# Two-layer graph attention kernel: opening, the last batch's score stage and the closing chain rearranged

## The chip, the cores and the metric

The kernel runs on the 8 cores of one Trainium2 chip. Each core works alone on two of the sixteen batches, and no core talks to another. The metric is the device time of the slowest core in microseconds. Engine names in the profile: PE is TensorE (PEld its weight loads), DVE is VectorE, ACT is ScalarE, POOL is GpSimd, SP is SyncE, from which most DMAs are issued.

## The reference

Inputs of one batch are x (1024 rows of 256), adj (1024 x 1024, holding 0 and 1, symmetric), four gate vectors, a bias, and the weights of the second layer. With adj holding only 0 and 1, the first layer needs one gate only.

```python
# layer 0, then x = layernorm(x + ...)
e0 = leaky(einsum('bid,bjd->bij', h * a0[:, 0], h))        # 1024 x 1024, symmetric
alpha = sigmoid(where(adj == 1, e0, neg_inf))              # the score stage computes this
out0 = einsum('bij,bjd->bid', alpha, h) + bias
# layer 1, again x = layernorm(x + ...); H = 4 heads, F = 64
Wh = (X @ W).reshape(B, N, H, F)
e = leaky_relu(e_src[:, :, None, :] + e_dst[:, None, :, :], 0.2)
alpha = softmax(where(A > 0, e, -1e9), axis=2)
out1 = elu(einsum('bijh,bjhf->bihf', alpha, Wh))
```

The kernel also carries a slow general path in case that inputs are out of range. A flag, worked out from a few range checks along the way (`seen`, `worst`, `limit`), decides at the end whether it runs. In these runs it doesn't.

## The kernel before

One instruction stream per engine is written out by hand, and semaphores tie the streams together. The order in the code is the order on the engine. `RT` is 8 row tiles of 128, `KT` 2, `H` 4, `F` 64, `B` 2 batches on a core. `over_batches` runs, on every engine, `prepare(0, ...)`, then `main(b, prepare_next, finish_last)` for each batch: pieces of the next batch's preparation and of the last batch's finish are slotted into `main` by number.

One batch goes through these stages.

- **Score stage.** Scores are symmetric, so tile t computes only the columns from t*128 on. Per tile: PE `score(t)` into PSUM; ACT `squash(t)` (two Tanh); DVE `leak(t)` (max of both); ACT `high_alpha(t)` (float16 high part of alpha+1, and in later batches a second instruction that writes alpha+1 back in place); POOL `split_alpha(t)` (float16 low part, semaphore `alpha_ready`); DVE `mask_own(t)` (times the edge matrix); PE `turn(t)` transposes the masked-out mirror part; DVE `mask_turned(t)` masks it; PE `add_up(t)` multiplies with x (24 matmuls and one for the bias); DVE `take_sum(t)` takes the sum out of its PSUM bank (semaphore `sum_taken`; `add_up(t+2)` uses the same bank and waits for it), then statistics, and `normalise`. In the last batch `take_sum` also does row tile t of the first batch's output (`add_last`, `stats_last`, `gather_last`).
- **Edges.** `build_edge(t)` on DVE or `late_edge(t)` on ACT turn adjacency tile t into float16. `LATE_EDGES` is tiles 4 to 7, done on ACT. In batch 0 the adjacency comes in column halves, and ACT does the far halves too (`far_edge`).
- **Checks.** ACT's `check_adj(t)` and `check_x` run over the inputs for the range flag. Nothing waits for them but the flag, a scratch tile and the next batch's loads.
- **Value stage.** `turn_x1(t)` on PE, `x1_part(t)` on ACT (high part), `split_x1(t)` on DVE (low part), `value(t)` on PE, `take_values(t)` on ACT.
- **Attention.** 32 steps n = 8h + t: ACT `lift`, DVE `make_step`, PE 16 groups of matmuls. DVE also prepares the next head's weights and takes finished heads out (`take_head`, `invert`).
- **Closing.** Head by head: divide by the softmax sum (`invert`), Exp and Relu, add x1; then mean and variance of each row (`bn_stats` on halves of 128 columns, `bn_aggr`), `scale_closing` on POOL (a `pow` of -0.5), shift on DVE, and the last scaling of eight row tiles shared between DVE and ACT, each pair of tiles followed by one store.

The names in the profile are those of the memory: `values` holds `alpha_parts` (high and low part of alpha+1) in the score stage, `weights` the masked weights, later the steps; `prod_full` is `attended`, the heads' sums; `x_parts` covers `x1_parts` too; `x_rows` names x1 as well; `x_cols` holds Exp results in the closing.

## Time and profile before

| what | value |
|---|---|
| three timed runs | 242.31, 242.42, 242.49 us; median 242.42 |
| the profiled execution's own time | 242.2 us |
| its span on the slowest core (core 3) | 240.4 us |
| spans of the 8 cores | 239.1 to 240.4 us |
| granted TensorE clock, mean of each core | 0.957 to 0.970 |
| busy share PE, DVE, ACT, POOL | 85%, 82%, 77%, 26% |
| share of the chain that ended last: PE, DVE, ACT | 35%, 18%, 17% |

No engine is idle for long, and none is busy throughout: which of them is waited for changes from stage to stage. On the time axis of the profiled execution, batch 0's score stage lasts to about 56 us, its values to 64, its attention to 121; the last batch's score stage to about 160, its values to 169, its attention to 222, and the closing chain to 234. The stretch from there to 240.4 holds the landing of the last stores and the flag's branches.

### The profile page before, as it was taken

What the parts mean: (1) busy time and instruction counts of PE and PEld (TensorE: products, weight loads), DVE (VectorE), ACT (ScalarE), POOL (GpSimd) and SP (SyncE); (2) the same over time, 40 slices, a digit from 0 to 9 for tenths busy, and PEclk for the clock granted to TensorE, in tenths of its full rate; (3) what the DMA queues carried; (4) which work ended last, traced back from release to release, by engine and by line L of the source; (5) the groups of instructions that cost most, each with busy time, mean ns of one, the idle gap of its engine ahead of it and who ended that gap; (6) DMA issues with size and microseconds to landing.
All of it is one profiled execution on the core that took longest, in us unless ns stands there. A gap on an engine that the chain in (4) does not pass through costs nothing.

```text
span 240.4 us, 7307 instructions; the slowest of 8 cores (239.1 to 240.4 us)
## 1 busy us (share of the span) xinstructions
PE 204.1 (85%) x3006; PEld 177.7 (74%) x3006; DVE 197.9 (82%) x457; ACT 184.0 (77%) x280; POOL 62.0 (26%) x90
## 2 busy tenths in 40 slices
PE   8696989998989899979979869997999999799000
PEld 8253779996659799979857649886789999799000
DVE  1896689978699999999977599986599999989870
ACT  2779999795569998958899975977589999791130
POOL 2323356474000000000073785634000022220040
PEclk9997999999999999999999979999999999999855
DMA  6999204103992000003000000010200000000023
GB/s 141 297 305 315 85 1 131 47 4 97 329 292 74 3 3 3 3 3 90 5 0 3 0 0 3 0 61 30 87 5 1 3 3 5 0 4 5 0 77 106
DMA packets 7522, 15.76 MB, mean 66 GB/s; under 512 B 795, under 2 KB 3132, under 8 KB 7228
## 3 DMA queue, kind: packets, MB, share of 16 engines
q1 hardware_dynamic: 7340, 15.24, 20.5%
q8 instruction: 25, 0.41, 0.7%
q14 instruction: 13, 0.11, 0.2%
q10 hardware_dynamic: 144, 0.00, 0.0%
HBM read 13.15 MB, written 2.10 MB: 63 GB/s over the span
## 4 chain that ended last, share of the span: by engine, by line
PE 35%; DVE 18%; ACT 17%; issue 12%; DVEq 7%; ACTq 3%; DMA 3%; POOL 2%; POOLq 1%; SPq 0%
PE ps L1012 13%; PE ps L1123 9%; ACT alpha L815 6%; PE ps L1039 3%; DVE weights L1422 3%; PE ps L1127 3%; DMA x_cols<-in_xT_halves 3%; PE ps L972 2%; DVEq L1521 2%; ACT ps L639 1%; ACT alpha L638 1%; ACT edge L665 1%; PE ps L1026 1%; DVE alpha L1231 1%; ACTq L718 1%
## 5 line engine op out<-in xcount | busy, mean ns | idle before, releaser
L1123 PE MATMUL ps<-step_rhs,weights 128*128 128x130 f16 x1024 | 82.6, 219 | 3.8 <-DVE weights L1422 3.6
L1123 PEld LDWEIGHTS ps<-step_rhs,weights 128*128 128x128 f16 x1024 | 63.6, 97 | 5.0 <-DVE weights L1422 2.4
L815 ACT ACTIVATE alpha<-weights,dst_steep 128x1024 bf16<-128x1024 f32 x58 | 62.7, 1138 | 5.9 <-DVE weights L1422 5.1
L1127 PE MATMUL ps<-edge_rhs,edge 128*128 128x65 f16 x768 | 67.1, 193 | 0.0
L1127 PEld LDWEIGHTS ps<-edge_rhs,edge 128*128 128x128 f16 x768 | 58.9, 97 | 0.0
L1012 PE MATMUL ps<-x_parts,weights 128*128 128x256 f16 x384 | 46.1, 279 | 2.5 <-DVE x_rows L1308 2.5
L1012 PEld LDWEIGHTS ps<-x_parts,weights 128*128 128x128 f16 x384 | 37.9, 100 | 7.6 <-issue 2.8
L510 POOL TENSOR_TENSOR values<-alpha,values 128x896 f16<-128x896 f32 (+7 forms) x15 | 19.0, 1268 | 84.4 <-ACT alpha L653 70.8
L1422 DVE TENSOR_TENSOR weights<-alpha,edge 128x1024 f16<-128x1024 bf16 x58 | 39.6, 708 | 0.6 <-ACT alpha L815 0.6
L716 ACT ACTIVATE step_rhs<-adj_cols,minus_one 128x1024 f16<-128x1024 int32 x15 | 17.1, 1140 | 0.4
L1243 DVE TENSOR_TENSOR weights<-values,edge 128x2048 f16<-128x2048 f16 (+7 forms) x16 | 12.9, 807 | 3.2 <-POOL values L510 2.1
L972 PE MATMUL ps<-cols_hi,gated_hi 128*128 128x512 f16 (+3 forms) x44 | 11.1, 336 | 4.1 <-ACT gated_hi L681 2.1
L1231 DVE TENSOR_TENSOR alpha<-alpha,ps 128x896 f32<-128x896 f32 (+7 forms) x15 | 10.8, 718 | 3.9 <-ACT ps L639 3.8
L573 POOL TENSOR_TENSOR prod_full<-prod_full,inv_sum 128x512 f32<-128x512 f32 x3 | 3.9, 1302 | 34.0 <-DVE inv_sum L1550 34.0
L638 ACT ACTIVATE alpha<-ps 128x896 f32<-128x896 f32 (+7 forms) x15 | 9.2, 612 | 4.3 <-PE ps L972 2.6
L1039 PE MATMUL ps<-W_hi,x_parts 128*128 128x264 f16 x64 | 12.0, 276 | 0.0
L972 PE MATMUL ps<-cols_hi,gated_lo 128*128 128x512 f16 (+3 forms) x44 | 11.1, 337 | 0.6 <-DVE gated_lo L1249 0.6
L972 PE MATMUL ps<-cols_lo,gated_hi 128*128 128x512 f16 (+3 forms) x44 | 11.1, 337 | 0.0
L991 PE MATMUL ps<-ident_half,values 128*128 128x128 f16 x112 | 8.6, 219 | 3.0 <-POOL values L510 2.9
L1298 DVE TENSOR_TENSOR weights<-ps,edge 128x1792 f16<-128x1792 f16 (+6 forms) x14 | 9.5, 681 | 1.4 <-PE ps L991 1.4
L518 POOL TENSOR_TENSOR rstd<-var,minus_half 128x1 f32<-128x1 f32 x16 | 10.0, 627 | 2.3
L991 PEld LDWEIGHTS ps<-ident_half,values 128*128 128x128 f16 x112 | 6.9, 98 | 4.9 <-POOL values L510 4.3
(190 smaller groups left out, 384.9 us busy)
## 6 DMA issues: line engine op xcount, KB each, us to landing
adj_cols<-in_adjT SPq DMA_DIRECT2D x9, 512.0 KB, 9.7
adj_cols<-in_adjT_halves SPq DMA_DIRECT2D x6, 512.0 KB, 12.3
x_cols<-in_xT_halves SPq DMA_DIRECT2D x4, 512.0 KB, 5.1
x_rows<-in_x_tiles SPq DMA_DIRECT2D x2, 1024.0 KB, 11.3
out<-prod_leak SPq DMA_DIRECT2D x2, 512.0 KB, 3.3
out<-x_rows SPq DMA_DIRECT2D x4, 256.0 KB, 2.6
adj_cols<-in_adjT_halves SPq DMA_DIRECT2D x2, 256.0 KB, 10.7
W_ext<-in_W SPq DMA_DIRECT2D x1, 256.0 KB, 13.4
```

Source lines behind the costliest of these rows:

```text
L510: nc.gpsimd.tensor_tensor(alpha_parts[:, t % 2, 1, 0:width], alpha[:, t % 2, 0:width], alpha_parts[:, t % 2, 0, 0:width], ALU.subtract).th ...
L716: nc.scalar.activation(unused[:, 0:N], adj_cols[:, t, :], ACT.Relu, bias=minus_one[:], accum_out=seen[:, t:t + 1]).then_inc(adj_checked, 1)
L815: nc.scalar.activation(above[:, k % RING, :], src_all[:, h, :], ACT.Relu, bias=dst_steep[:, t, h:h + 1], scale=STEEP).then_inc(above_ready, 1)
L972: last = nc.tensor.matmul(dst, lhs[:, c, own], rhs[:, c, cut], start=(n == 0), stop=(n == len(terms) - 1))
L991: last = nc.tensor.transpose(turned_parts(t)[:, part, j * P:(j + 1) * P], alpha_parts[:, t % 2, part, (j + 1) * P:(j + 2) * P], ident_half[:])
L1012: nc.tensor.matmul(total, weight_parts[:, w, j, t * P:(t + 1) * P], x_parts[:, r, j, :], start=(n == 0), stop=False)
L1039: last = nc.tensor.matmul(ps[:, 4 + t % 2, 0:DX], cols[:, t, c, :], w[:, c, :], start=(n == 0), stop=(n == len(terms) - 1))
L1123: last = nc.tensor.matmul(bank[:, at:at + 2 * F1], step[:, n % STEPS, own], step_rhs[:, part, j, h, :], start=(h >= 1 and i % 3 == 0 and j ...
L1127: last = nc.tensor.matmul(bank[:, at + F1:at + 2 * F1], edge[:, j, own], edge_rhs[:, part, j, h, :], start=False, stop=(j == RT - 1 and pa ...
L1231: last = nc.vector.tensor_tensor(own, own, score_banks(t)[:, 0:width], ALU.max)
L1243: last = nc.vector.tensor_tensor(weight_parts[:, :, t, t * P:N], alpha_parts[:, t % 2, :, 0:width], edge[:, t:t + 1, t * P:N].to_broadcast ...
L1422: nc.vector.tensor_tensor(step[:, n % STEPS, :], above[:, k % RING, :], edge[:, n % RT, :], ALU.min).then_inc(step_ready, 1)
```

## The change

1. **Opening (batch 0).** VectorE builds the near halves of edge tiles 1 to 6 (before: 1 to 3), and the far halves of tiles 1 to 3 (`build_far`, semaphore `far_built`); ScalarE keeps near tile 7 and far tiles 4 to 7. `leak(1)` moves ahead of `mask_own(0)`. ScalarE copies the low parts of x before `high_alpha(1)`, no longer after. PE's `score(3)` waits for the first instruction of `leak(1)` (`first_banks_free`).
2. **W's norms.** `square_norms` makes two columns in place of 256, and VectorE's `reduce_max` over them is as narrow.
3. **x's low part for the next batch.** `split_next_x`: one instruction of 2048 columns behind step 23 becomes four of 512 behind steps 24 to 27.
4. **Last batch's score stage.** The low part of tile 0 moves from GpSimd to VectorE (`low_first`, ahead of `take_head(3)`), and ScalarE's second instruction for tile 0 goes. VectorE builds edge tiles 4 and 5, behind `mask_own(0)` and ahead of `invert`. The sum's way out of PSUM (`free_sum`) is parted from the rest of `take_sum` and comes ahead of the next `leak`. ScalarE's `check_adj(0)` to `(3)` at tiles 4 to 7 become `check_adj(0)` and `(1)` at tiles 6 and 7; the others follow behind tile 7, now four in place of two.
5. **Closing.** Head 2 is inverted inside the attention loop and then scaled by ScalarE row tile by row tile (`grow_late`, eight Relu and eight Exp of 64 columns with a scale from memory). Statistics are cut at 192 and 64 columns. The root is a Sqrt on ScalarE and a reciprocal on VectorE (`take_roots`, `invert_roots`). ScalarE scales tiles 1, 2, 3, 6, 7 (before: 2, 3, 6, 7), VectorE 0, 4, 5, and ScalarE issues the last store itself. The check on the least sum becomes one maximum over the inverses.

The core of the diff:

```diff
+
+        def late_edges_of(b):
+            return LATE_EDGES[2:] if later(b) else LATE_EDGES[-1:]
...
+                if later(b) and t == 0:
+                    nc.scalar.activation(high, own, ACT.Identity, bias=ones[:, 0:1]).then_inc(alpha_high, 1)
+                elif later(b):
                     nc.scalar.activation(high, own, ACT.Identity, bias=ones[:, 0:1])
                     nc.scalar.activation(own, own, ACT.Identity, bias=ones[:, 0:1]).then_inc(alpha_high, 1)
...
-                        for t in LATE_EDGES:
+                        for t in late_edges_of(b):
                             late_edge(b, t)
-                        far_edge(1)
                     if later(b):
...
                 for t in range(2, RT):
-                    high_alpha(b, t - 1)
                     if b == 0 and t == 2:
                         copy_x_low(0)
                         copy_x_low(1)
+                    high_alpha(b, t - 1)
...
-                    if b == 0 and t in (2, 3):
-                        for far in range(2, 5) if t == 2 else range(5, RT):
+                    if b == 0 and t in (3, 4):
+                        for far in range(FAR_BY_VECTOR + 1, 6) if t == 3 else range(6, RT):
...
                     elif closing(b):
-                        check_adj(t - 4)
+                        if t >= 6:
+                            check_adj(t - 6)
...
-                for t in range(RT - 4, RT - 2):
+                for t in range(2 if closing(b) else RT - 4, RT - 2):
...
+                def grow_late():
+                    act.wait_ge(late_inverted, 1)
+                    for t in range(RT):
+                        last = nc.scalar.activation(closing_out[:, t, H - 2, :], attended[:, t, H - 2, 0:F], ACT.Relu,
+                                                    scale=inv_sum[:, t, H - 2:H - 1])
+                    last.then_inc(late_relu, 1)
+                    for t in range(RT):
+                        last = nc.scalar.activation(closing_exp[:, t, H - 2, :], attended[:, t, H - 2, 0:F], ACT.Exp,
+                                                    scale=inv_sum[:, t, H - 2:H - 1])
+                    last.then_inc(closing_grown, 1)
...
+            def take_roots(half):
+                cut = slice(half * RT // 2, (half + 1) * RT // 2)
+                act.wait_ge(closing_var, half + 1)
+                nc.scalar.activation(root1[:, cut], moments1[:, cut, 1], ACT.Sqrt, bias=eps[:, 0:1]).then_inc(closing_root, 1)
+
...
+            def close():
+                nc.scalar.activation(root1[:, 0:1], eps[:, 0:1], ACT.Sqrt)
+                act.drain()
+                take_roots(0)
+                normalise_closing(0, range(1, RT // 4))
+                normalise_closing(0, range(RT // 4, RT // 2))
+                take_roots(1)
+                normalise_closing(1, range(3 * RT // 4, RT))
+                act.drain()
+                act.dma_start(out[B - 1].rearrange("(t p) d -> p t d", p=P)[:, 3 * RT // 4:RT, :], x_rows[:, 3 * RT // 4:RT, :]
+                              ).then_inc(stored, 16)
 
...
+            def build_far(t):
+                dve.wait_ge(far_adj_in[group_of(t)], 16)
+                nc.vector.tensor_scalar(edge[:, t, HN:N], adj_cols[:, t, HN:N], 1.0, None, ALU.is_equal).then_inc(far_built, 1)
...
+            def low_first(b):
+                dve.wait_ge(alpha_high, b * RT + 1)
+                nc.vector.scalar_tensor_tensor(alpha_parts[:, 0, 1, :], alpha[:, 0, :], 1.0, alpha_parts[:, 0, 0, :], ALU.add, ALU.subtract
+                                               ).then_inc(first_low, 1)
...
-                    add_last(t)
+                def free_sum(t):
+                    finish_last(("added", t))
                     if t == 0:
                         dve.wait_ge(x_rows_in, b * 16 + 16)
...
+                if b == 0:
+                    build_far(1)
+                    leak(b, 1)
                 mask_own(b, 0)
+                if later(b):
+                    for t in LATE_EDGES:
+                        if t not in late_edges_of(b):
+                            build_edge(b, t)
                 if b == 0:
-                    leak(b, 1)
                     mask_turned(0)
                 finish_last(("invert", H - 1))
                 for s in range(1, RT + 2):
...
                         mask_turned(s - 1)
                     if b == 0 and s == 1:
                         mask_own(b, 1)
+                    if s >= 3 and later(b):
+                        free_sum(s - 3)
+                    if b == 0 and s + 1 <= FAR_BY_VECTOR:
+                        build_far(s + 1)
                     if s + 1 < RT:
                         leak(b, s + 1)
                     if s < RT and (s > 1 or later(b)):
...
-                def split_next_x():
-                    nc.vector.tensor_tensor(x_parts[:, 1], x_rows[:], x_parts[:, 0], ALU.subtract).then_inc(x_split, 1)
+                def split_next_x(piece):
+                    cut = slice(piece * RT // 4, (piece + 1) * RT // 4)
+                    last = nc.vector.tensor_tensor(x_parts[:, 1, cut], x_rows[:, cut], x_parts[:, 0, cut], ALU.subtract)
+                    if piece == 3:
+                        last.then_inc(x_split, 1)
...
+            def finish_late():
+                own = closing_out[:, :, H - 2, :]
+                dve.wait_ge(late_relu, 1)
+                nc.vector.tensor_tensor(own, own, x1_by_head[:, :, H - 2, :], ALU.add)
+                dve.wait_ge(closing_grown, H - 1)
+                dve.drain()
+                nc.vector.scalar_tensor_tensor(own, closing_exp[:, :, H - 2, :], 1.0, own, ALU.min, ALU.add)
...
+            def invert_roots(half):
+                cut = slice(half * RT // 2, (half + 1) * RT // 2)
+                dve.wait_ge(closing_root, half + 1)
+                nc.vector.reciprocal(rstd1[:, cut], root1[:, cut])
+                dve.drain()
+                nc.vector.scalar_tensor_tensor(shift1[:, cut], moments1[:, cut, 0], -1.0, rstd1[:, cut], ALU.mult, ALU.mult
+                                               ).then_inc(closing_shift, 1)
...
             def close():
                 finish_closing(H - 1)
-                nc.vector.tensor_reduce(least[:], attended[:, :, :, F], AX_XY, ALU.min)
-                dve.drain()
-                note_least()
+                nc.vector.tensor_reduce(worst[:, CHECK_AT[9]:CHECKS], inv_sum[:], AX_XY, ALU.max)
+                dve.drain()
                 for half in range(2):
-                    rows = range(half * RT // 2, (half + 1) * RT // 2)
-                    for t in rows:
-                        nc.vector.bn_stats(closing_stats[:, t, 1, :], x_rows[:, t, D // 2:D])
-                    dve.drain()
-                    for t in rows:
-                        last = nc.vector.bn_aggr(moments1[:, t, :], closing_stats[:, t].rearrange("p k s -> p (k s)"))
-                    last.then_inc(closing_var, 1)
+                    for t in range(half * RT // 2, (half + 1) * RT // 2):
+                        nc.vector.bn_stats(closing_stats[:, t, 1, :], x_rows[:, t, (H - 1) * F:D])
                     if half == 0:
                         nc.vector.tensor_tensor(limit[:], worst[:], limit[:], ALU.is_gt)
+                        dve.drain()
+                        gather(0)
                 nc.vector.reduce_max(beyond[:], limit[:], AX_X).then_inc(beyond_ready, 1)
-                for half in range(2):
-                    dve.wait_ge(closing_rstd, half + 1)
-                    first, middle, end = half * RT // 2, half * RT // 2 + RT // 4, (half + 1) * RT // 2
-                    cut = slice(middle, end)
-                    nc.vector.scalar_tensor_tensor(shift1[:, cut], moments1[:, cut, 0], -1.0, rstd1[:, cut], ALU.mult, ALU.mult
-                                                   ).then_inc(closing_shift, 1)
-                    for t in range(first, middle):
-                        nc.vector.tensor_scalar(x_rows[:, t, :], x_rows[:, t, :], moments1[:, t, 0:1], rstd1[:, t:t + 1],
-                                                ALU.subtract, ALU.mult).then_inc(closing_low_ready, 1)
+                invert_roots(0)
+                gather(1)
+                normalise_rows(BY_VECTOR[0])
+                invert_roots(1)
+                normalise_rows(BY_VECTOR[1])
 
             constants()
             over_batches(prepare, 4, main, finish)
```

Order on DVE from the last lookups of batch 0's attention to the first tiles of the last batch's score stage (L1208 is `build_edge`, L1231 `leak`, L1476 and L1479 `take_head(3)`, L1243 `mask_own(0)`, L1548 and L1550 `invert`, L1298 `mask_turned(0)`), before:

```order
L1208 TENSOR_SCALAR edge<-adj_cols 128x1024 x4
L1231 TENSOR_TENSOR alpha<-alpha,ps 128x1024
L1231 TENSOR_TENSOR alpha<-alpha,ps 128x896
L1476 TENSOR_TENSOR boosted<-ps,exp_src 128x390
L1476 TENSOR_TENSOR boosted<-ps,exp_src 128x130
L1479 TENSOR_TENSOR prod_full<-boosted,ps 128x6x65
L1479 TENSOR_TENSOR prod_full<-boosted,ps 128x2x65
L1243 TENSOR_TENSOR weights<-values,edge 128x2x1024
L1548 TENSOR_SCALAR inv_sum<-prod_full 128x8
L1550 RECIPROCAL inv_sum<-inv_sum 128x8
L1298 TENSOR_TENSOR weights<-ps,edge 128x2x7x128
```

and with the change (L1256 `build_edge`, L1283 `leak`, L1294 `low_first`, L1559 and L1562 `take_head(3)`, L1305 `mask_own(0)`, L1629 and L1631 `invert`, L1362 `mask_turned(0)`):

```order
L1256 TENSOR_SCALAR edge<-adj_cols 128x1024 x4
L1283 TENSOR_TENSOR alpha<-alpha,ps 128x1024
L1283 TENSOR_TENSOR alpha<-alpha,ps 128x896
L1294 SCALAR_TENSOR_TENSOR values<-alpha,values 128x1024
L1559 TENSOR_TENSOR boosted<-ps,exp_src 128x390
L1559 TENSOR_TENSOR boosted<-ps,exp_src 128x130
L1562 TENSOR_TENSOR prod_full<-boosted,ps 128x6x65
L1562 TENSOR_TENSOR prod_full<-boosted,ps 128x2x65
L1305 TENSOR_TENSOR weights<-values,edge 128x2x1024
L1256 TENSOR_SCALAR edge<-adj_cols 128x1024 x2
L1629 TENSOR_SCALAR inv_sum<-prod_full 128x8
L1631 RECIPROCAL inv_sum<-inv_sum 128x8
L1362 TENSOR_TENSOR weights<-ps,edge 128x2x7x128
```

`low_first` stands ahead of `take_head(3)`, and two edge tiles stand between `mask_own(0)` and `invert`.

Order on ACT at tiles 6 and 7 of the last batch's score stage and behind them (L638, L639 `squash`; L652, L653 `high_alpha`; L716 `check_adj`; L705 `check_x`; L759 `x1_part`; L873 the first batch's output), before:

```order
L716 ACTIVATE step_rhs,seen<-adj_cols,minus_one 128x1024
L652 ACTIVATE values<-alpha,ones 128x256
L653 ACTIVATE alpha<-alpha,ones 128x256
L638 ACTIVATE alpha<-ps 128x128
L639 ACTIVATE ps<-ps 128x128
L652 ACTIVATE values<-alpha,ones 128x128
L653 ACTIVATE alpha<-alpha,ones 128x128
L716 ACTIVATE step_rhs,seen<-adj_cols,minus_one 128x1024 x3
L705 ACTIVATE step_rhs,seen<-x_cols 128x2048
L759 ACTIVATE x_parts<-ps 128x256 x2
L873 ACTIVATE prod_leak<-prod_leak,shift,rstd 128x256 x4
```

and with the change (L650, L651; L666, L667; L729; L718; L773; L914):

```order
L729 ACTIVATE step_rhs,seen<-adj_cols,minus_one 128x1024
L666 ACTIVATE values<-alpha,ones 128x256
L667 ACTIVATE alpha<-alpha,ones 128x256
L650 ACTIVATE alpha<-ps 128x128
L651 ACTIVATE ps<-ps 128x128
L666 ACTIVATE values<-alpha,ones 128x128
L667 ACTIVATE alpha<-alpha,ones 128x128
L729 ACTIVATE step_rhs,seen<-adj_cols,minus_one 128x1024 x5
L718 ACTIVATE step_rhs,seen<-x_cols 128x2048
L773 ACTIVATE x_parts<-ps 128x256 x2
L914 ACTIVATE prod_leak<-prod_leak,shift,rstd 128x256 x4
```

Behind `high_alpha(7)` there are now five instructions of `check_adj` ahead of `check_x` and `x1_part(0)`, before there were three.

Order on ACT at the end, before (L815 `lift`, L797 Exp, L859 the last scaling):

```order
L815 ACTIVATE alpha<-weights,dst_steep 128x1024 x6
L797 ACTIVATE x_cols<-prod_full 128x8x64
L800 ACTIVATE prod_full<-prod_full 128x8x64
L815 ACTIVATE alpha<-weights,dst_steep 128x1024 x4
L797 ACTIVATE x_cols<-prod_full 128x8x64 x2
L859 ACTIVATE x_rows<-x_rows,shift,rstd 128x256 x4
```

and with the change (L841 `lift`; L809, L813 `grow_late`; L823 Exp of head 3; L883 the root; L888 the last scaling):

```order
L826 ACTIVATE prod_full<-prod_full 128x8x64
L841 ACTIVATE alpha<-weights,dst_steep 128x1024 x4
L809 ACTIVATE x_rows<-prod_full,inv_sum 128x64 x8
L813 ACTIVATE x_cols<-prod_full,inv_sum 128x64 x8
L823 ACTIVATE x_cols<-prod_full 128x8x64
L892 ACT_TABLE_LOAD
L892 ACTIVATE root<-eps 128x1
L883 ACTIVATE root<-moments,eps 128x4
L888 ACTIVATE x_rows<-x_rows,shift,rstd 128x256 x3
L883 ACTIVATE root<-moments,eps 128x4
L888 ACTIVATE x_rows<-x_rows,shift,rstd 128x256 x2
L900 DMA out<-x_rows 128x2x256
```

Sixteen short instructions and a table load are new on ACT, and the root stands between two lots of scaling.

## Rows read from the trace of the kernel before

**Rows 1.** Instructions in order of time, opening: start us, us, engine, line, operation, [idle before]

```profile
16.69 1.09 DVE L1208 TENSOR_SCALAR edge<-adj_cols 128x512 f16<-128x512 int32 x3
...
21.81 1.03 PE L972 MATMUL ps<-cols_hi,gated_hi 128*128 128x512 f16 x2 [2.01 <-DVE alpha L1234]
...
35.68 2.78 PE L1012 MATMUL ps<-x_parts,weights 128*128 128x256 f16 x24 [0.55 <-DVE x_rows L1308]
```

**Rows 2.** The same, end of batch 0's score stage, VectorE and GpSimd

```profile
53.05 0.41 DVE L1188 TENSOR_REDUCE worst<-ps 128x1 f32<-128x256 f32 x1
...
53.96 2.03 DVE L1195 SCALAR_TENSOR_TENSOR W_lo<-W_ext,W_hi 128x16 f16<-128x16 f32 x1
...
53.83 2.13 POOL L469 TENSOR_TENSOR cols_lo<-x_cols,cols_hi 128x1024 f16<-128x1024 f32 x1
```

**Rows 3.** The same, start of the last batch, VectorE and GpSimd

```profile
104.94 2.28 DVE L1460 TENSOR_TENSOR x_parts<-x_rows,x_parts 128x2048 f16<-128x2048 f32 x1
...
115.17 2.50 DVE L1208 TENSOR_SCALAR edge<-adj_cols 128x1024 f16<-128x1024 int32 x4
...
121.66 0.76 DVE L1476 TENSOR_TENSOR boosted<-ps,exp_src 128x390 f32<-128x390 f32 x2 [1.76 <-PE ps L1127]
...
123.42 1.23 DVE L1243 TENSOR_TENSOR weights<-values,edge 128x2048 f16<-128x2048 f16 x1 [0.16 <-POOL values L510]
...
124.72 1.71 DVE L1548 TENSOR_SCALAR inv_sum<-prod_full 128x8 f32<-128x8 f32 x1
...
123.91 2.49 POOL L510 TENSOR_TENSOR values<-alpha,values 128x896 f16<-128x896 f32 x1 [0.68 <-ACT alpha L653]
```

**Rows 4.** The same, last batch's score stage, ScalarE

```profile
120.92 1.04 ACT L665 ACTIVATE edge<-adj_cols 128x1024 f16<-128x1024 int32 x1
...
128.00 1.89 ACT L866 ACTIVATE x_parts<-prod_full 128x2048 f32<-128x2048 f32 x1
...
150.49 1.13 ACT L716 ACTIVATE step_rhs<-adj_cols,minus_one 128x1024 f16<-128x1024 int32 x1
...
154.44 1.91 ACT L705 ACTIVATE step_rhs<-x_cols 128x2048 f16<-128x2048 f32 x1
...
157.64 0.66 ACT L759 ACTIVATE x_parts<-ps 128x256 f16<-128x256 f32 x2 [1.20 <-PE ps L1026]
...
161.47 0.38 ACT L759 ACTIVATE x_parts<-ps 128x256 f16<-128x256 f32 x1
```

**Rows 5.** The same stage, VectorE and PE

```profile
137.15 0.69 DVE L1231 TENSOR_TENSOR alpha<-alpha,ps 128x512 f32<-128x512 f32 x1 [1.97 <-ACT ps L639]
...
137.75 1.69 DVE L1243 TENSOR_TENSOR weights<-values,edge 128x1280 f16<-128x1280 f16 x1
...
149.57 0.28 DVE L1231 TENSOR_TENSOR alpha<-alpha,ps 128x128 f32<-128x128 f32 x1
...
140.25 4.45 PE L1012 MATMUL ps<-x_parts,weights 128*128 128x256 f16 x24 [1.96 <-DVE x_rows L1308]
```

**Rows 6.** The closing chain, with two short ScalarE instructions and the table load

```profile
216.22 1.89 DVE L1422 TENSOR_TENSOR weights<-alpha,edge 128x1024 f16<-128x1024 bf16 x3
...
221.66 1.65 DVE L1538 BATCH_NORM_STATS2 closing_stats<-x_rows 128x6 f32<-128x128 f32 x8
...
223.45 0.76 DVE L1476 TENSOR_TENSOR boosted<-ps,exp_src 128x390 f32<-128x390 f32 x2
...
230.20 1.02 POOL L565 TENSOR_TENSOR rstd<-var,minus_half 128x4 f32<-128x4 f32 x1
...
232.84 1.09 ACT L859 ACTIVATE x_rows<-x_rows,shift,rstd 128x256 f32<-128x256 f32 x2 [0.30 <-DVE shift L1631]
...
172.93 0.32 ACT L830 ACTIVATE exp_leak<-dst_rel,log_scale 128x32 f32<-128x32 f32 x1 [0.30 <-DVE src_rel L1488]
...
173.16 0.31 ACT L831 ACTIVATE exp_full<-dst_rel,log_scale 128x32 f32<-128x32 f32 x1
...
2.61 1.28 ACT L681 ACT_TABLE_LOAD   x1 [2.61 <-DVE gate L1161]
```

147 lines of the change are left out of this document (88 added, 59 removed).

## The prediction

> **What bounds the kernel now.** I read the chain of waits first. PE holds a third of it, VectorE and ScalarE a sixth each, so no engine bounds it throughout; each edit has to be priced in its own stage. Then I read every engine in order of time around each edit.
>
> Opening: PE waits 2.01 us for VectorE at 21.81 and another 0.55 at 35.68 [rows 1]. At 21.81 two 512-column matmuls take 1.03 us where the same pair elsewhere takes 0.6: the granted clock is at the lower of its two levels after that wait. From 35.68 on PE runs without gaps.
>
> End of batch 0's score stage: a VectorE instruction on 16 columns (L1195) takes 2.03 us. It started 0.13 us behind a GpSimd subtraction of 2.13 us and ended with it [rows 2].
>
> Last batch, score stage. VectorE is busy from 104.94 to 119.90, idles 1.76 us until PE's attention ends, then takes out head 3, masks tile 0, and is held up again: a TENSOR_SCALAR of 8 columns at 124.72 takes 1.71, until GpSimd's L510 ends at 126.40 [rows 3]. ScalarE's Exp of the last output starts at 128.00 [rows 4], and ScalarE then works without a break until the scores of tile 4, for which VectorE waits 1.97 until 137.15 [rows 5]. Only then, behind leak(4), mask_own(3) and the add of the old output, comes the instruction that frees the sum bank; PE has waited 1.96 for it and runs 24 matmuls in 4.45 us, against 2.78 in [rows 1]: the clock fell again [rows 5]. That looks like PE's stage. But VectorE has no gap worth naming from 137.15 to leak(7) at 149.57, and ScalarE follows it with three checks and check_x, to wait only 1.20 us before x1_part(0) at 157.64 [rows 4]. So VectorE, and behind it ScalarE, are as tight as PE.
>
> Closing: VectorE reaches take_head(3) at 223.45, directly behind eight bn_stats [rows 6]. From there to the last scaling's end (232.84 + 1.09 = 233.93) are 10.48 us of one chain.
>
> **The change part by part.**
>
> *Opening.* VectorE gets three near edges and three far ones, each 1.09/3 = 0.36 us [rows 1], in all 2.2 us, ahead of work that PE waits for; ScalarE is relieved and brings tile 2's scores some 1.5 us earlier. leak(1) ahead of mask_own(0) lets score(3) start at about 21.4 in place of 21.81, but mask_turned(0) ends some 1.5 us later. Carried through to the free bank, which PE waits for at 35.68, I get 35.5. Bounds: all of PE's 2.01 and 0.55 goes, and the slow clock's 1.5 with it: -2.5 at most, I take -1 as the reachable end; the six edges add up at the front: +0.6. I take **-0.15**, since VectorE is the waited-for engine in both rows.
>
> *W's norms.* The maximum over 256 columns takes 0.41 [rows 2], over two about 0.14. So L1195 would start at 53.69 in place of 53.96, ahead of GpSimd's 53.83. Then it takes 0.2 and PE's next transposes come 0.7 sooner. It can as well fail (0), if GpSimd starts first. I take **-0.7**.
>
> *x's low part.* 2.28 us becomes four of about 0.6 [rows 3]. PE's attention ends about 1.5 earlier (it stalled behind the long one), but VectorE has the same work and reaches 115.17 at best unchanged, +0.2 likely. PE's gain meets the next term.
>
> *Last batch.* low_first costs 1.2 (half of 2.28 [rows 3]) and fits into the 1.76 that VectorE idled, since PE no longer sets that point. VectorE is through with take_head(3) at about 123.05 (before: 123.25). Then it and GpSimd's low part of tile 1 come in line: GpSimd's own time is about 1.85 (it was held up by L1243's end at 124.65 and ended at 126.40), mask_own(0) 1.23, two edges 2 x 2.50/4 = 1.25, invert 0.45: 123.05 + 4.78 = 127.8 [rows 3]. Before, invert ended at 126.7. The division on GpSimd and Exp wait for it, so Exp starts at 129.0 and not at 128.00 [rows 4]: +1.0. What ScalarE saves (one instruction of tile 0, two edges of 1.04 each) lies ahead of Exp and turns into waiting there. From Exp to 137.15 ScalarE has no gap, so leak(4) is 1.0 late.
>
> From there VectorE saves the early free_sum(0), 0.45, now inside its 1.97 of waiting, and 0.35 of waiting for PE's turned tile; free_sum(3) ahead of leak(7) costs 0.4. leak(7) is 0.6 late. Behind it come five checks, not three. A check costs (154.44 - 150.49)/3 = 1.32 [rows 4], the two more 2.63, of which 1.20 lies in ScalarE's wait. x1_part(0) is late by 0.6 + 2.63 - 1.20 = 2.0, and with it the value stage, which catches up some 0.6 because VectorE's side of it is ready earlier. That is +1.4. Half of one more collision like that at 137.75 (1.69 us for 1280 columns where 2048 take 1.23, so 0.9 lost [rows 5]) makes **+1.9**. Bounds: no waiting at all on VectorE before leak(7), -1.9; four such collisions, +4.
>
> That same row weighs a rule. In [rows 3] the 8-column TENSOR_SCALAR ended with L510, and L1243 in [rows 5] lost 0.9 us while GpSimd worked. The Trainium skill, "SBUF — State Buffer", section "Who interferes with whom", says that VectorE instructions with two SBUF inputs, and tensor_scalar in its two-port modes, share a port pair with GpSimd, and that the later one blocks fully; the trace agrees, with 1.71 and 1.69 us. By that rule the two edges can't run beside GpSimd's low part; if they could, Exp would be late by nothing and the sum 1.0 us less.
>
> *Closing.* Head 2 is inverted behind step 29. Steps 29 to 31 took 1.89 from 216.22 [rows 6], so the inverse is there at about 217.4. Then ScalarE runs sixteen instructions of 64 columns with a scale from memory. Two of 32 columns with a bias from memory start 0.23 apart (172.93, 173.16 [rows 6]); 64 columns, about 0.25. That is 4.0: Exp is done at 221.45. VectorE adds 0.7 and does eight bn_stats of 192 columns, at 1.65/8 = 0.2 for 128 about 0.27 each, 2.2. take_head(3) starts at 224.6 and not at 223.45: +1.15. At 0.2 apart it would be +0.3. Behind it the check of the least sum, narrower statistics and the root (1.02 of pow goes [rows 6]) shorten the way to the first shift by 1.1, but the second root stands behind three scalings on ScalarE (about 0.5 each by 1.09 for two), which leaves 0.3. The Sqrt's table load (1.28 [rows 6]) falls into ScalarE's wait for the variance, 2 us. **+0.85**; bounds -0.3 and +1.2. The last store is issued by another queue: 0.
>
> Sum: -0.15 - 0.7 + 1.9 + 0.85 = +1.9. The profiled execution took 242.2, the median of the runs is 242.42; on the median: **244.3**.
>
> **The rivals.** *PE's score stage was the bound after all.* For it: 1.96 of waiting and 1.7 of slow clock at one place [rows 5], and the free bank now comes ahead of leak(4). If leak(7) comes as much earlier as add_up(2) ends earlier (2.9), x1_part(0) is 2.9 - 1.43 = 1.5 early, not 2.0 late, and the catch-up stays at 0.4: 244.3 - 1.9 - 1.9 = 240.5. It decides if high_alpha(7) ends before 148.9 (150.6 now). Against it: VectorE's gapless 12 us.
>
> *Opening in full and closing hidden.* Opening -1, closing -0.2, last batch +1.2: 242.42 - 1 - 0.7 + 1.2 - 0.2 = 241.7.
>
> *Pile-up.* Collisions at mask_own(3), the old output's add and mask_own(4) cost 0.9 each, and PE's clock falls in the wait for x1: +2.2, 246.5.
>
> *Nothing to measure.* The lock at L1195 goes, closing costs 0.3, the last batch 0.5 (checks hidden by an earlier leak(7)): 242.4.
>
> **How the numbers follow.** A measurement can tell about 0.2%, 0.5 us. Forecast with its near misses (243.0 to 245.3) 0.50; pile-up 0.13; nothing 0.11; PE's bound 0.17; opening in full 0.09. The forecast's own range is 243.0 to 245.3; for 8 in 10 it takes in 241.5 to 246.0. Faster 0.26, same 0.11, slower 0.63.
>
> **What would show it.** Exp of the last output 1 us later against the start of the last batch's squash(0), ScalarE idle ahead of it; add_up(2) of the last batch at full clock; five checks directly behind high_alpha(7) and PE waiting for x1_part(0); L1195 at 0.2 us; Exp of head 2 ending 4 us behind its inverse, and VectorE waiting. I am wrong if ScalarE waits for PE before x1_part(0), if the sixteen short instructions take under 3 us, or if the opening's bank comes free before 35.

## The result, and the profile after

The changed kernel takes **246.51 us** (median of 4 runs, 246.19 to 246.71); the kernel before, timed on the same chip, 242.39 us (242.31 to 242.49). The ratio is 1.0168, 95% interval 1.0151 to 1.0186: slower by 4.1 us, where I had forecast 1.9. That is 1.2 us above the forecast's own range (243.0 to 245.3) and 0.5 us above the range given for 8 in 10 (up to 246.0).

The page of the changed kernel, parts 1 and 4 (busy time of each engine, and the chain that ended last):

```profile
span 244.6 us, 7336 instructions; the slowest of 8 cores (242.6 to 244.6 us)
...
PE 205.5 (84%) x3010; PEld 178.0 (73%) x3010; DVE 201.3 (82%) x468; ACT 183.7 (75%) x291; POOL 57.4 (23%) x85
...
DVE 30%; ACT 23%; PE 19%; DVEq 10%; issue 7%; ACTq 4%; DMA 3%; POOL 1%; SPq 0%
```

The busy shares are within three points of those of before. The chain isn't: PE's share of it fell from 35% to 19%, VectorE's rose from 18% to 30%, ScalarE's from 17% to 23%. So the work that ends last runs less through PE, and the time is nevertheless longer.

To see where, I read eleven landmarks on each of cores 0 to 3, the slower die in both kernels, and took the median of each distance in us. The first landmark comes at other times on other cores and in other executions (between 13.2 and 15.9 us on four cores of one execution), so distances are compared and not starts. The landmarks: the Tanh of tile 0's second half; the instruction that frees the first sum bank; the one of the last sum; `src_rows` at the values' end; the last batch's first Tanh; the Exp of the last output; the end of the last high part; x1's first part; `src_rows` again; the end of step 31; the end of the span. "Far", "checks", "edges" and "head 2" are the four experiments that undo one part each, "four" the one that undoes all four.

| stretch | before | after | far | checks | edges | head 2 | four |
|---|---|---|---|---|---|---|---|
| first Tanh to first free bank | 21.48 | 21.38 | 21.38 | 21.38 | 21.38 | 21.38 | 21.38 |
| to the last sum of batch 0 | 21.55 | 21.79 | **20.97** | 21.79 | 21.79 | 21.79 | 20.97 |
| values | 8.50 | 8.51 | 8.51 | 8.51 | 8.51 | 8.51 | 8.51 |
| attention of batch 0 | 50.04 | 50.27 | 50.26 | 50.25 | 50.25 | 50.25 | 50.26 |
| last batch, first Tanh to Exp | 12.81 | 13.56 | 13.57 | 13.57 | **12.35** | 13.57 | 12.35 |
| to the end of the last high part | 22.59 | 23.26 | 23.25 | **21.67** | 23.24 | 23.25 | 21.66 |
| to x1's first part | 7.06 | 8.58 | 8.59 | **5.94** | 8.59 | 8.59 | 5.94 |
| values of the last batch | 12.67 | 12.17 | 12.17 | 12.80 | 12.16 | 12.17 | 13.16 |
| attention, to the end of step 31 | 47.78 | 48.33 | 48.32 | 48.32 | 48.43 | **47.78** | 47.89 |
| closing, to the end of the span | 22.01 | 22.22 | 22.05 | 22.19 | 21.97 | 21.96 | 21.87 |

After less before, these give -0.10, +0.24, +0.01, +0.23, +0.75, +0.67, +1.52, -0.50, +0.55 and +0.21, in all +3.6. The last batch's score stage with its values is the greater part, +2.4. The last row is loose, as it holds the landing of the stores: on the eight cores of the kernel before it goes from 21.75 to 22.47. From the end of step 31 to the end of the last scaling it is 15.82 before and 16.02 to 16.08 after. The rows below are of core 3 of the changed kernel unless said otherwise, the core on which [rows 1] to [rows 6] were read.

**Batch 0.** ScalarE, and what waited for it on VectorE and PE:

```profile
35.83 0.63 ACT L669 ACTIVATE values<-alpha 128x512 f16<-128x512 f32 x1
...
37.14 1.89 ACT L718 ACTIVATE step_rhs<-x_cols 128x2048 f16<-128x2048 f32 x1
...
40.68 0.36 ACT L650 ACTIVATE alpha<-ps 128x256 f32<-128x256 f32 x1
```

```profile
35.38 0.42 DVE L1372 SCALAR_TENSOR_TENSOR x_rows<-ps,x_rows 128x256 f32<-128x256 f32 x1
...
41.35 0.42 DVE L1283 TENSOR_TENSOR alpha<-alpha,ps 128x256 f32<-128x256 f32 x1 [0.63 <-ACT ps L651]
...
46.60 2.78 PE L1060 MATMUL ps<-x_parts,weights 128*128 128x256 f16 x24 [0.51 <-DVE x_rows L1372]
```

The Tanh of tile 6 starts 5.30 us behind the instruction that frees the first bank (40.68 - 35.38). In the kernel before, by the two rows that follow and the free bank at 35.11, high part 4 starts at 34.52 and that Tanh at 39.38, 4.27 behind:

```profile
34.52 0.63 ACT L655 ACTIVATE values<-alpha 128x512 f16<-128x512 f32 x1
...
39.38 0.36 ACT L638 ACTIVATE alpha<-ps 128x256 f32<-128x256 f32 x1
```

Two of ScalarE's far edges now stand behind the Tanh of tile 4, ahead of high part 4 and the long check of x. VectorE waits 0.63 us for tile 6, and PE 0.51 for a bank.

W's norms, VectorE:

```profile
54.26 0.15 DVE L1236 TENSOR_REDUCE worst<-ps 128x1 f32<-128x2 f32 x1
...
54.91 0.17 DVE L1243 SCALAR_TENSOR_TENSOR W_lo<-W_ext,W_hi 128x16 f16<-128x16 f32 x1
```

This went as forecast: 0.15 for 0.41 and 0.17 for 2.03 us [rows 2].

**The last batch's score stage.** VectorE, and under it GpSimd:

```profile
120.77 1.23 DVE L1294 SCALAR_TENSOR_TENSOR values<-alpha,values 128x1024 f16<-128x1024 f32 x1
...
123.91 2.67 DVE L1305 TENSOR_TENSOR weights<-values,edge 128x2048 f16<-128x2048 f16 x1 [0.16 <-issue]
126.51 1.28 DVE L1256 TENSOR_SCALAR edge<-adj_cols 128x1024 f16<-128x1024 int32 x2
...
128.13 0.21 DVE L1631 RECIPROCAL inv_sum<-inv_sum 128x8 f32<-128x8 f32 x1
...
137.54 0.42 DVE L1372 SCALAR_TENSOR_TENSOR x_rows<-ps,x_rows 128x256 f32<-128x256 f32 x1 [0.82 <-POOL prod_leak L595]
138.68 0.69 DVE L1283 TENSOR_TENSOR alpha<-alpha,ps 128x512 f32<-128x512 f32 x1 [0.72 <-ACT ps L651]
139.29 1.69 DVE L1305 TENSOR_TENSOR weights<-values,edge 128x1280 f16<-128x1280 f16 x1
140.90 1.38 DVE L1661 SCALAR_TENSOR_TENSOR prod_leak<-x_parts,prod_leak 128x256 f32<-128x256 f32 x1
...
144.71 1.31 DVE L1305 TENSOR_TENSOR weights<-values,edge 128x1024 f16<-128x1024 f16 x1
145.94 0.41 DVE L1661 SCALAR_TENSOR_TENSOR prod_leak<-x_parts,prod_leak 128x256 f32<-128x256 f32 x1
...
151.76 0.28 DVE L1283 TENSOR_TENSOR alpha<-alpha,ps 128x128 f32<-128x128 f32 x1
```

```profile
123.62 1.89 POOL L530 TENSOR_TENSOR values<-alpha,values 128x896 f16<-128x896 f32 x1 [64.22 <-ACT alpha L667]
...
140.81 1.18 POOL L530 TENSOR_TENSOR values<-alpha,values 128x512 f16<-128x512 f32 x1 [0.52 <-ACT alpha L667]
...
144.29 1.18 POOL L595 TENSOR_TENSOR prod_leak<-prod_full,x_rows 128x512 f32<-128x512 f32 x1
```

In three places a GpSimd instruction is under way first, and VectorE's, with both inputs in SBUF, gets through only behind its end. 123.62 + 1.89 = 125.51, and the mask of tile 0, which took 1.23 us where it came first [rows 3], ends 1.07 behind that. The old output's add (L1661) starts 0.09 behind GpSimd's low part of tile 4, takes 1.38 us and ends 0.29 behind it, while the same add of the next tile takes 0.41. The mask of tile 4 takes 1.31 and ends 0.55 behind GpSimd's L595, in the kernel before it took 0.69:

```profile
142.23 0.69 DVE L1243 TENSOR_TENSOR weights<-values,edge 128x1024 f16<-128x1024 f16 x1
```

The bank is free at 137.96 and PE's 24 matmuls run at full clock:

```profile
139.67 2.78 PE L1060 MATMUL ps<-x_parts,weights 128*128 128x256 f16 x24
```

against 4.45 us in [rows 5]. The wait ahead of them doesn't by itself settle their clock. In the kernel before it is 1.95 to 1.97 us on all eight cores; on cores 0 to 3 the matmuls then take 4.12 to 4.45 us, on cores 4 to 7 2.78. Core 4:

```profile
140.31 2.78 PE L1012 MATMUL ps<-x_parts,weights 128*128 128x256 f16 x24 [1.96 <-DVE x_rows L1308]
```

On those four cores the stretches from Exp to the values' end take 22.16, 6.29 and 12.88, and on cores 0 to 3 22.59, 7.06 and 12.67: the lower clock at this one place costs 1.0 us, as much as the median spans of the two dies differ (240.2 and 239.2 us). ScalarE's wait for PE ahead of x1's first part is 1.20 us with the lower clock [rows 4] and 0.43 without. So the column "before" holds 1.0 us that the change takes away: all eight cores of the changed kernel have 2.78 here.

Of the bank's early release nobody on the way to x1 gains, since VectorE reaches leak(7) at 151.76, 35.81 us behind the batch's first Tanh (at 115.95), and before 34.38 behind it (149.57 - 115.19).

ScalarE from there on. Five checks of 1.32 us, then the check of x, and x1's first part at 161.35 with no wait ahead of it. PE's transposes for it start at 157.56:

```profile
152.67 1.13 ACT L729 ACTIVATE step_rhs<-adj_cols,minus_one 128x1024 f16<-128x1024 int32 x1
...
157.95 1.15 ACT L729 ACTIVATE step_rhs<-adj_cols,minus_one 128x1024 f16<-128x1024 int32 x1
...
159.27 1.91 ACT L718 ACTIVATE step_rhs<-x_cols 128x2048 f16<-128x2048 f32 x1
...
161.35 0.66 ACT L773 ACTIVATE x_parts<-ps 128x256 f16<-128x256 f32 x2
```

```profile
157.56 0.60 PE L1074 MATMUL ps<-ident,x_rows 128*128 128x128 f32 x4
```

The waits of the same stage on core 2 (us in total, times, longest) show that ScalarE had room for the checks earlier:

```profile
ACT values L666 <- DVE alpha L1283: 7.3, 4, 3.3
```

**Closing.** ScalarE and VectorE:

```profile
220.70 2.02 ACT L809 ACTIVATE x_rows<-prod_full,inv_sum 128x64 f32<-128x64 f32 x8 [0.99 <-DVE inv_sum L1631]
222.63 2.00 ACT L813 ACTIVATE x_cols<-prod_full,inv_sum 128x64 f32<-128x64 f32 x8
...
231.43 1.28 ACT L892 ACT_TABLE_LOAD   x1
...
236.81 1.09 ACT L888 ACTIVATE x_rows<-x_rows,shift,rstd 128x256 f32<-128x256 f32 x2 [0.48 <-DVE shift L1708]
```

```profile
222.76 0.69 DVE L1688 TENSOR_TENSOR x_rows<-x_rows 128x512 f32<-128x512 f32 x1 [0.29 <-ACT x_rows L809]
224.73 0.69 DVE L1691 SCALAR_TENSOR_TENSOR x_rows<-x_cols,x_rows 128x512 f32<-128x512 f32 x1 [1.28 <-ACT x_cols L813]
225.50 2.18 DVE L1619 BATCH_NORM_STATS2 closing_stats<-x_rows 128x6 f32<-128x192 f32 x8
227.82 0.76 DVE L1559 TENSOR_TENSOR boosted<-ps,exp_src 128x390 f32<-128x390 f32 x2
```

The sixteen short instructions take 3.93 us (220.70 to 224.63), VectorE waits 1.28 for the last of them. From take_head(3) to the last scaling's end are 10.1 us (227.82 to 237.90), before 10.48.

### The profile page after: what moved, and what is told of

Read it like the earlier page. It is cut to its first block, busy times and chain, and to the rows that moved or that the text cites. A ratio compares the mean times of both kernels' runs of the same rounds, so it can differ in the third digit from the quotient of the medians.

```text
span 244.6 us, 7336 instructions; the slowest of 8 cores (242.6 to 244.6 us)
## 1 busy us (share of the span) xinstructions
PE 205.5 (84%) x3010; PEld 178.0 (73%) x3010; DVE 201.3 (82%) x468; ACT 183.7 (75%) x291; POOL 57.4 (23%) x85
## 3 DMA queue, kind: packets, MB, share of 16 engines
HBM read 13.15 MB, written 2.10 MB: 62 GB/s over the span
## 4 chain that ended last, share of the span: by engine, by line
DVE 30%; ACT 23%; PE 19%; DVEq 10%; issue 7%; ACTq 4%; DMA 3%; POOL 1%; SPq 0%
ACT alpha L841 6%; PE ps L1171 6%; DVE weights L1502 5%; ACT step_rhs L729 4%; PE ps L1060 3%; DMA x_cols<-in_xT_halves 3%; PE ps L1087 3%; DVE edge L1256 2%; DVE alpha L1283 2%; DVEq L1628 2%; DVEq L1547 2%; PE ps L1175 2%; ACT step_rhs L718 2%; DVEq L1380 2%; DVE weights L1305 1%
## 5 line engine op out<-in xcount | busy, mean ns | idle before, releaser
L841 ACT ACTIVATE alpha<-weights,dst_steep 128x1024 bf16<-128x1024 f32 x58 | 62.7, 1137 | 3.7 <-DVE weights L1502 2.9
L1060 PE MATMUL ps<-x_parts,weights 128*128 128x256 f16 x384 | 44.5, 272 | 1.7 <-DVE weights L1362 1.1
L1060 PEld LDWEIGHTS ps<-x_parts,weights 128*128 128x128 f16 x384 | 36.8, 98 | 6.7 <-issue 1.2
L530 POOL TENSOR_TENSOR values<-alpha,values 128x896 f16<-128x896 f32 (+6 forms) x14 | 16.5, 1178 | 86.0 <-ACT alpha L667 71.6
L729 ACT ACTIVATE step_rhs<-adj_cols,minus_one 128x1024 f16<-128x1024 int32 x15 | 17.1, 1142 | 0.6
L1305 DVE TENSOR_TENSOR weights<-values,edge 128x2048 f16<-128x2048 f16 (+7 forms) x16 | 15.0, 937 | 1.0 <-POOL values L530 0.8
L1017 PE MATMUL ps<-cols_hi,gated_hi 128*128 128x512 f16 (+3 forms) x44 | 11.6, 348 | 4.4 <-ACT gated_hi L695 2.1
L650 ACT ACTIVATE alpha<-ps 128x896 f32<-128x896 f32 (+7 forms) x15 | 9.1, 608 | 6.8 <-DVE weights L1502 4.2
L1283 DVE TENSOR_TENSOR alpha<-alpha,ps 128x896 f32<-128x896 f32 (+7 forms) x15 | 10.8, 718 | 4.2 <-ACT ps L651 4.1
L1017 PE MATMUL ps<-cols_hi,gated_lo 128*128 128x512 f16 (+3 forms) x44 | 11.7, 351 | 0.3 <-DVE gated_lo L1311 0.3
L1017 PE MATMUL ps<-cols_lo,gated_hi 128*128 128x512 f16 (+3 forms) x44 | 11.6, 348 | 0.0
L1396 DVE TENSOR_TENSOR x_parts<-ps,x_parts 128x256 f16<-128x256 f32 x16 | 6.5, 420 | 5.0 <-ACT x_parts L773 5.0
L666 ACT ACTIVATE values<-alpha,ones 128x896 f16<-128x896 f32 (+6 forms) x7 | 5.0, 715 | 7.3 <-DVE alpha L1283 7.3
```

Source lines behind the costliest of these rows:

```text
L530: nc.gpsimd.tensor_tensor(alpha_parts[:, t % 2, 1, 0:width], alpha[:, t % 2, 0:width], alpha_parts[:, t % 2, 0, 0:width], ALU.subtract).th ...
L729: nc.scalar.activation(unused[:, 0:N], adj_cols[:, t, :], ACT.Relu, bias=minus_one[:], accum_out=seen[:, t:t + 1]).then_inc(adj_checked, 1)
L841: nc.scalar.activation(above[:, k % RING, :], src_all[:, h, :], ACT.Relu, bias=dst_steep[:, t, h:h + 1], scale=STEEP).then_inc(above_ready, 1)
L1017: last = nc.tensor.matmul(dst, lhs[:, c, own], rhs[:, c, cut], start=(n == 0), stop=(n == len(terms) - 1))
L1060: nc.tensor.matmul(total, weight_parts[:, w, j, t * P:(t + 1) * P], x_parts[:, r, j, :], start=(n == 0), stop=False)
L1283: last = nc.vector.tensor_tensor(own, own, score_banks(t)[:, 0:width], ALU.max)
```

## The experiments

Twelve kernels, each timed in five rounds beside the kernel before. Ratios are to the kernel before, whose own is 1; the changed kernel's is 1.0168.

### Undoing one part each

**Far edges** one tile earlier on ScalarE:

```diff
-                    if b == 0 and t in (3, 4):
-                        for far in range(FAR_BY_VECTOR + 1, 6) if t == 3 else range(6, RT):
+                    if b == 0 and t in (2, 3):
+                        for far in range(FAR_BY_VECTOR + 1, 6) if t == 2 else range(6, RT):
```

> The changed kernel (246.5) with ScalarE's four far edges of batch 0 back behind the squashes of tiles 2 and 3 in place of 3 and 4. Theory, ScalarE's order: in the changed kernel the two edges behind squash(4) push the high part of tile 4, the check of x and squash(6) back by 1.3 us, VectorE waits 0.6 us for squash(6) and PE 0.5 for the bank; here squash(6) comes before VectorE asks for it, the batch's sixth sum is 0.8 us earlier, and the time is 245.7. Rival, VectorE's load: three far and three near edges more on VectorE pace the stage, ScalarE's order changes nothing: 246.5.

Measured 245.23 us, ratio 1.0121 (1.0089 to 1.0153). The stage to the last sum is 0.82 shorter, and no other moves but the loose last one (22.05 for 22.22). ScalarE's order was a cost of its own, which I had left out.

**Checks** back at tiles 4 to 7 of the last batch:

```diff
-                        if t >= 6:
-                            check_adj(t - 6)
+                        check_adj(t - 4)
...
-                for t in range(2 if closing(b) else RT - 4, RT - 2):
+                for t in range(RT - 4, RT - 2):
```

> The changed kernel (246.5) with the last batch's checks of adj back at tiles 4 to 7, so that three and not five of them stand between the last high part and the first part of x1. Theory, the checks are on the path: x1's first part comes 2.6 us earlier, the value stage gives 0.5 of it back, 244.4. ScalarE waits 3.3, 1.3 and 1.9 us for VectorE in that stage, so the checks fit there. Rival, the stage is bound by VectorE up to the last sum: x1's first part is held by PE's transposes at 158 and only 0.6 us comes back: 245.9.

Measured **242.54 us**, ratio 1.0007 (0.9990 to 1.0024): with this one move undone the kernel is level with the one before, 1.9 us below what I expected. x1's first part comes 2.64 earlier behind the last high part, as expected. Not expected: the last high part itself comes 1.59 earlier. VectorE and GpSimd of that run, core 2:

```profile
138.80 0.69 DVE L1282 TENSOR_TENSOR alpha<-alpha,ps 128x512 f32<-128x512 f32 x1 [0.72 <-ACT ps L651]
139.41 1.69 DVE L1304 TENSOR_TENSOR weights<-values,edge 128x1280 f16<-128x1280 f16 x1
141.02 0.41 DVE L1660 SCALAR_TENSOR_TENSOR prod_leak<-x_parts,prod_leak 128x256 f32<-128x256 f32 x1
...
143.87 0.68 DVE L1304 TENSOR_TENSOR weights<-values,edge 128x1024 f16<-128x1024 f16 x1
```

```profile
141.48 1.16 POOL L530 TENSOR_TENSOR values<-alpha,values 128x512 f16<-128x512 f32 x1 [1.06 <-ACT alpha L667]
142.59 1.18 POOL L595 TENSOR_TENSOR prod_leak<-prod_full,x_rows 128x512 f32<-128x512 f32 x1
```

Here GpSimd's low part of tile 4 starts 2.68 us behind leak(4) (141.48 - 138.80), since a check stands ahead of ScalarE's high part; in the changed kernel it starts 2.13 behind (140.81 - 138.68). The 0.55 us decide which of the two engines comes first, and both hold-ups (0.97 and 0.63) are gone.

**One check only**, behind the Tanh of tile 4, to part the two effects:

```diff
-                        if t >= 6:
-                            check_adj(t - 6)
+                        if t != 5:
+                            check_adj(max(t - 5, 0))
...
-                for t in range(2 if closing(b) else RT - 4, RT - 2):
+                for t in range(3 if closing(b) else RT - 4, RT - 2):
```

> The changed kernel (246.5) with one check of the last batch moved: it stands behind squash(4), and four in place of five follow the last high part. Theory, collisions decided by ScalarE's timing: the check sets ScalarE's high part of tile 4 back by about 0.5 us, so GpSimd's low part of that tile starts behind VectorE's add of the old output (0.41 us and not 1.38) and mask_own(4) takes 0.7 and not 1.3; leak(7) comes 1.0 to 1.6 us earlier, the check itself is worth 1.3, and the time is 243.9. Rival, the check alone counts: 1.3 less, 245.2.

Measured 243.09 us, ratio 1.0039 (1.0015 to 1.0063). Exp to the last high part takes 21.67 (1.6 less), from there to x1's first part 7.27 (1.31 less, one check). Both effects stand apart, and the rival, one check's worth, is out.

**Edges 4 and 5** of the last batch back on ScalarE:

```diff
-            return LATE_EDGES[2:] if later(b) else LATE_EDGES[-1:]
+            return LATE_EDGES if later(b) else LATE_EDGES[-1:]
```

> The changed kernel (246.5) with the last batch's edges of tiles 4 and 5 back on ScalarE. Theory, VectorE's path to the inverse: 1.28 us less in front of the inverse, of which squash(2) on ScalarE, which stands before Exp, lets 0.9 through: the Exp comes 0.9 us earlier and the time is 245.6. Rival, collisions: GpSimd's low part of tile 1 holds VectorE up in mask_own(0) in any case, and the Exp is shifted into other collisions; 246.1 to 246.5.

Measured 245.26 us, ratio 1.0128 (1.0096 to 1.0161). The Exp comes 1.21 earlier, nearly the whole 1.28 of the two edges, and everything behind it too.

**Head 2** by whole instructions:

```diff
-                    grow_late()
+                    grow_closing(H - 2)
...
-                    if h >= 1 and t == 5:
+                    if h >= 1 and t == 5 and not (closing(b) and h == H - 1):
...
+                    invert(b, H - 2)
+                    finish_closing(H - 2)
                     add_closing(1)
-                    finish_late()
```

> The changed kernel (246.5) with head 2 inverted, divided and added behind step 31 by whole instructions on VectorE as before, the rest of the new closing kept. Theory: the sixteen short instructions (4.0 us) and VectorE's waits of 0.3 and 1.3 us for them are gone, but 3.4 us of VectorE's own work come back behind step 31: take_head(3) stands 5.9 us behind step 31 in place of 6.0, and step 31 is 0.5 earlier without the inverse among the steps; in all -0.6, 245.9. Rival, the short instructions hide behind the steps: 247.5, since VectorE's 1.4 us of inverting and dividing are back on the path.

Measured 246.26 us, ratio 1.0164 (1.0131 to 1.0197); the interval doesn't tell it from the changed kernel. The stages do: step 31 ends 0.55 earlier, which is the inverse that no longer stands among the steps. From there to the last scaling's end it takes 15.94, and 16.04 with the short instructions. Against the rival, nothing got longer.

### One part alone on the kernel before

**W's norms** (the narrow matmuls and maximum of the change, nothing else):

> The kernel before (242.4) with the narrow norms of W alone. Theory, as predicted for this part: the maximum over two columns takes 0.15 in place of 0.41 us, the 16-column split of W starts ahead of GpSimd's subtraction and takes 0.2 in place of 2.03, PE's transposes behind it come 0.65 earlier, and the time is 241.75. Rival, VectorE then waits for the last sum and nothing comes back, or GpSimd's instruction starts first and the lock stays: 242.4.

Measured 241.84 us, ratio 0.9985 (0.9962 to 1.0008). The interval holds 1, but the stage to the last sum is 20.97 for 21.55, 0.58 less, and nothing behind it gives it back.

**The whole closing** (all of part 5 of the change, nothing else):

> The kernel before (242.4) with the whole new closing alone (head 2 inverted among the steps, sixteen short instructions on ScalarE, wider first statistics, roots on ScalarE, the last store from ScalarE's queue). My forecast for this part was +0.85: 243.25. By the stage times of the changed kernel (up to step 31 +0.55, from there to the end 0.0 to +0.25) it is +0.7: 243.1. Rival, the earlier runs only gained by chance and the parts of the new closing cancel: 242.4.

Measured 242.57 us, ratio 1.0010 (0.9992 to 1.0027). Step 31 comes 0.54 later, the last scaling ends 0.22 later behind it (16.04 for 15.82), 0.76 in all. In the time, 0.2 above that of the kernel before beside it (242.37), part of it is hidden by the opening, which is 0.41 shorter than before's (21.07 for 21.48). Before has a gap there in which VectorE waits for nothing that the profile shows (core 0):

```profile
31.09 0.49 DVE L1234 TENSOR_SCALAR alpha<-alpha 128x640 f32<-128x640 f32 x1 [0.50 <-issue]
```

This kernel and the changed one don't have it, the norms-only kernel keeps its 21.49. Why it comes and goes with code elsewhere stays open; of the change's -0.10 in the opening it may be the whole.

### Undoing several, and what then binds

**Three** (far edges, checks, both edges; the diffs above together):

> The changed kernel (246.5) with three of its moves undone at once: far edges behind the squashes of tiles 2 and 3, checks at tiles 4 to 7, both late edges of the last batch on ScalarE. Theory, the three costs lie one behind another and add up: -4.0 - 0.8 to -1.3 - 1.2, 240.3, below the kernel before (242.4). Rival, they share the same slack: with the edges back on ScalarE the checks lose the idle time that they lay in, and GpSimd's instructions of tile 4 move into VectorE's path again: 242.0 to 242.5.

Measured 241.23 us, ratio 0.9960 (0.9938 to 0.9983), faster than both kernels but 0.9 above the expectation. I had added up the times of the single runs, and two of them gave more than their stages (4.0 for 3.6, 1.3 for 0.8); the values of the last batch also take 13.15 here and 12.80 with the checks alone. **Four** (head 2 as well):

> The kernel of the run with three moves undone, and head 2 divided by whole instructions on VectorE as before. By the stage times of the single run of that edit (0.55 less up to step 31, 0.2 less behind it) 0.7 below the run with three, 239.6. Rival, the gain seen there is no more than the spread of the runs: the same as with three, 240.3.

Measured **240.50 us**, ratio 0.9920 (0.9898 to 0.9943), the lowest median here and faster than both kernels, 0.7 below "three" as expected. Each stage is within 0.1 as short as in the run that undid its part alone, with one exception: the last batch's values take 13.16, 1.0 more than in the changed kernel and 0.4 more than in "checks". What keeps its place in this kernel is the rest of the change: near and far edges on VectorE in the opening, the norms, x's low part in four, low_first, free_sum, the roots on ScalarE.

**Four, with the sums' old order**:

```diff
-                    if s >= 3 and later(b):
-                        free_sum(s - 3)
...
-                    if b == 0 or t == RT - 1:
-                        free_sum(t)
+                    free_sum(t)
```

> The kernel with four moves undone (240.5), and in the last batch the sum banks freed behind leak and mask_own again, as before. Theory, the early instruction costs VectorE 0.4 us ahead of each leak but frees PE, whose clock fell at this place in the kernel before (1.96 us of waiting and 24 matmuls in 4.45 us): VectorE is the bound from tile 4 on, so that the order is worth little, leak(7) comes 0.4 earlier and the last sums as late as now; 240.5 within 0.4. Rival, PE's wait and slow clock come back and cost the stage: 241.5 or more.

Measured 240.98 us, ratio 0.9941 (0.9921 to 0.9961), not told from "four". PE's row at that place, core 0:

```profile
138.32 2.78 PE L1059 MATMUL ps<-x_parts,weights 128*128 128x256 f16 x24 [1.62 <-DVE x_rows L1371]
```

The wait came back, 1.62 us and not 1.96, but the 24 matmuls took 2.78, on all eight cores: the granted clock stayed up. Exp to the last high part is 21.76, 0.1 later than in "four" and not 0.4 earlier, so freeing the bank early is worth 0.1 there as long as the clock holds; the attention behind takes 48.15 for 47.89, and why stays open. Before, the same stretch is 22.59 on the cores whose clock fell and 22.16 on those where it stayed up. So 0.4 of the difference is the clock, and another 0.4 is neither the clock nor this order.

**Four, without low_first** (tile 0's low part from two ScalarE outputs on GpSimd, as before):

> The kernel with four moves undone (240.5), and tile 0's low part of the last batch by GpSimd from ScalarE's two outputs again, as before. Theory: with low_first VectorE and GpSimd share the work and mask_own(0) is held up once, by GpSimd's low part of tile 1 (2.68 us for 1.23); without it GpSimd does tile 0 and then tile 1, and the hold-up stands at the inverse. From the start of the last batch's first squash to Exp 12.35 us with it, 12.8 as in the kernel before without it: 240.9. Rival, low_first is a loss, since VectorE's 1.23 us stand in front of take_head(3): 240.0.

Measured 242.29 us, ratio 0.9989 (0.9975 to 1.0004): low_first is worth 1.8 us here, not the 0.4 that I expected. First Tanh to Exp takes 14.14, the median of cores 0 to 3, which have 13.77 to 14.14. PE on core 0, and then on core 7:

```profile
122.41 1.07 PE L1031 MATMUL ps<-ident_half,values 128*128 128x128 f16 x14 [3.22 <-POOL values L530]
123.28 1.06 PE L1012 MATMUL ps<-cols_hi,gated_hi 128*128 128x512 f16 x2
```

```profile
123.60 0.95 PE L1031 MATMUL ps<-ident_half,values 128*128 128x128 f16 x14 [3.23 <-POOL values L530]
124.39 0.59 PE L1012 MATMUL ps<-cols_hi,gated_hi 128*128 128x512 f16 x2
```

PE is through with the attention 1.5 us sooner than before, which I put down to x's low part in four pieces (not tried alone), and waits 3.22 us for GpSimd's low part of tile 0. On seven of the eight cores it then does the next scores at the lower clock (1.06 for two matmuls that take 0.59 at the higher), and the stretch takes 13.77 to 15.07. On core 7, behind the same wait, the clock stays up and the stretch takes 12.81: that is 0.46 more than in "four", about the 0.4 of the theory. The rest of the 1.8 is the clock, which I had left out. Before, PE waited 1.72 there and its clock stayed up on all cores. "Four" isn't free of it either: behind waits of 1.24 and 0.60 us the clock falls on cores 1, 5 and 6, and the stretch takes 12.66 to 12.94 in place of 12.35.

**Four, with one check more ahead of the last high part**:

```diff
                     if t == RT - 1:
+                        if closing(b):
+                            check_adj(t - 4)
                         high_alpha(b, t)
```

> The kernel with four moves undone (240.5), and in the last batch the check behind squash(7) put ahead of the last high part, for which ScalarE waits 1.87 us, so that two and not three checks follow it. Theory, VectorE has become the bound: it reaches the subtraction for tile 0 of x1 only 2.1 us after ScalarE has made its part, so an earlier part is worth nothing: x1's first part comes about 1.1 us earlier (PE's transposes are then the limit), the value stage is as much longer, and the time stays at 240.5. Rival, the checks are still on the path, as they were in the changed kernel: 239.4.

Measured 240.88 us, ratio 0.9923 (0.9900 to 0.9945). x1's first part comes 0.73 earlier (5.21 for 5.94) and the values take 0.72 longer (13.88 for 13.16). The time stays where it was, as expected, and ScalarE now waits 0.67 us for PE ahead of x1's first part. So in "four" VectorE is the bound. Core 0 of "four", ScalarE and then, 2.1 us later, VectorE:

```profile
155.46 0.66 ACT L772 ACTIVATE x_parts<-ps 128x256 f16<-128x256 f32 x2
```

```profile
157.57 0.74 DVE L1395 TENSOR_TENSOR x_parts<-ps,x_parts 128x256 f16<-128x256 f32 x2
```

## Why the prediction missed

The direction was right, the size less than half. None of the signs that I had named for being wrong appeared: ScalarE didn't wait for PE ahead of x1_part(0), the short instructions took more than 3 us, and the bank came free at 35.38 on the core that I had read. The stages exceed my sum by 1.7 us: 0.8 is ScalarE's order in the opening, which has no term; 0.5 is the last batch, above all its collisions; 0.2 is x's low part, which I had priced but not added; 0.1 the norms. Step by step, with the stage medians:

- **Opening, -0.15.** Measured -0.10 to the first free bank. But I followed the opening only to that bank. The change also moves ScalarE's far edges from tiles 2 and 3 to 3 and 4, and that costs 0.82 behind the bank. **This is the step that failed: it is missing from the sum**; the diff showed it, and the trace of before shows ScalarE without a gap from 31.5 to 43.4 us.
- **W's norms, -0.7.** Measured -0.58, alone and, by the difference of "far" and before, in the changed kernel.
- **x's low part, +0.2.** +0.23, but the sum (-0.15 - 0.7 + 1.9 + 0.85) leaves it out.
- **Last batch up to Exp, +1.0.** +0.75. The mechanism held: GpSimd and the edges come in line on VectorE, and taking the edges out gives 1.21. The rule by which the edges can't run beside GpSimd's low part wasn't tried: they start at 126.51, 1.00 behind its end.
- **leak(7) late by 0.6, and +0.4 for half a collision more.** The time to the last high part grew by a further 0.67, so that in all it is 1.42 late and not 1.0. There were two collisions, not half of one (0.97 and 0.63). I had both in the pile-up rival, at 0.13. **This is the term that was mis-sized**: 0.45 for what undoing it shows to cost 1.6, part of which VectorE's savings in front of leak(7) hide. The Trainium skill, "SBUF — State Buffer", section "Who interferes with whom", says that issue order, not the shape of the operation, decides who blocks. The trace agrees with 1.38 us for the add that GpSimd's instruction preceded by 0.09 us, and 0.41 where VectorE's came 0.46 first. I had priced the collisions as chance events; they follow from the order, and the check at tile 4 had kept this one away.
- **Five checks, +1.4 at x1** (2.63 less the wait of 1.20). +1.52, no wait of ScalarE for PE. But as the price of moving the checks this was far too low: undoing it gives 1.59 + 2.64 - 0.63 = 3.6 by the stages and 4.0 by the times. I had counted ScalarE's wait of 1.20 for PE as room for the checks, though 0.77 of it is the lower clock (0.43 on the cores whose clock stayed up), which the change takes away, and "checks" has no wait there at all. The rest of the rearranged stage had gained 1.2 (before's 12.81 + 22.59 + 7.06 + 12.67 = 55.13, "checks" 53.98), and the moved checks covered this up. Of that, 1.0 is the clock: before's cores 4 to 7 take 54.13. That the term came out near the measured one is luck.
- **Catch-up, -0.6.** -0.50.
- **Closing, +0.85.** +0.55 up to step 31 and +0.22 behind it to the end of the last scaling; +0.76 alone. The sixteen instructions take 3.93 us by the trace, 4.0 by my estimate from two of 32 columns.

Of the rivals, "PE's score stage was the bound" had a true half: with the checks back, Exp to the last high part takes 21.67 and not 22.59. That is 0.9, not 2.9; 0.43 of it is PE's clock, which no longer falls (22.16 on before's cores 4 to 7), 0.1 the order of the sums (21.76 with the old order), and the rest isn't placed. The pile-up gave the measured time (246.5) by luck in part, for partly other reasons: PE's clock did not fall in the wait for x1, and the 0.8 of batch 0 wasn't in it.

The stages add up to 3.6 of the 4.1 us. The rest isn't placed: the first landmark comes 0.26 later, which is less than it differs from core to core.

## What to carry to other kernels

Follow every engine whose order the diff changes until it next waits, not only to the next semaphore that looks critical: ScalarE's two edges cost 0.8 us, in waits 6 and 11 us past the place where I stopped. Fill an engine's waits with work that nobody waits for, as these checks did, and keep that work there when the stage is rearranged: moving two of them cost 4.0 us, as much as the whole difference between the kernels. Look at every core before calling a slow stretch a part of the kernel: before's lower clock was on four cores of eight. And where two engines hold each other up by order of issue, write the order in which they will start beside each other for both versions before pricing anything.

## What I had not expected of the hardware

- Half a microsecond on ScalarE decided 1.6 us on VectorE (0.55 us later for GpSimd's low part, both hold-ups gone), though VectorE's own instructions and their order were the same.
- The same wait of PE was followed by either clock level. Behind 1.96 us in the kernel before, 24 matmuls took 4.12 to 4.45 us on four cores and 2.78 on the other four; behind 3.22 us, two matmuls took 1.06 us on seven cores and 0.59 on one; behind waits of 1.24 and 0.60 in "four", the clock fell on three cores of eight. It stayed up on all eight behind 1.62 us.
- ScalarE's short instructions with a scale from memory come 0.25 us apart for 64 columns, for Relu as for Exp (2.02 and 2.00 us for eight).
